# Local attention: weighted sums for two banks of probabilities at a time, with twelve probability tiles

## What was changed

`weigh` is emitted for the odd banks only, each time for the bank before and its own; the ring has twelve tiles; the counts that are waited for are adapted. The pairs stand at the places in the order where the odd banks' blocks stood: banks 0 and 1 of a round behind its eleventh score tile, banks 2 and 3 behind the third score tile of the next round.

```diff
+        SLOTS = 12
-        prob = place("prob", 8 * K, 8, CH)
+        prob = place("prob", 8 * K, SLOTS, CH)
...
-                for u in range(U):
+                for u in range(1, U, 2):
                     at(n + (4 * u + 6.5) / 16, "weigh", n, u)
...
-                pe.wait_ge(prob_ready, 4 * (m + 1))
+                pe.wait_ge(prob_ready, 8 * (m + 1))
...
-                if u == 0 and r >= 1:
+                if u == 1 and r >= 1:
                     pe.wait_ge(ot_copied, r)
-                elif u == 0:
+                elif u == 1:
                     pe.wait_ge(ffs[0].z_ready, NC)
-                for k, (j, queries, part) in enumerate(BLOCKS[c][u]):
-                    for p in range(4):
-                        mm = pe.matmul(ps[32 * p:32 * p + VCOLS, PV, queries], vhalf[:, j, 4 * gg + p, :],
-                                       prob[:, (4 * m + p) % 8, part], start=(u == 0 and k == 0), stop=(u == U - 1),
-                                       skip_group_check=True)
+                for bank in (u - 1, u):
+                    for k, (j, queries, part) in enumerate(BLOCKS[c][bank]):
+                        for p in range(4):
+                            mm = pe.matmul(ps[32 * p:32 * p + VCOLS, PV, queries], vhalf[:, j, 4 * gg + p, :],
+                                           prob[:, (8 * m + 4 * (bank - u + 1) + p) % SLOTS, part],
+                                           start=(bank == 0 and k == 0), stop=(bank == U - 1), skip_group_check=True)
                 mm.then_inc(pv_mm, 1)
...
-                if k >= 8 and p == 0:
-                    act.wait_ge(pv_mm, k // 4 - 1)
-                nc.scalar.activation(prob[:, k % 8, cols], ps[:, ring_bank(step), cols], ACT.Exp).then_inc(prob_ready, 1)
+                if k >= SLOTS and p == 0:
+                    act.wait_ge(pv_mm, (k - SLOTS) // 8 + 1)
+                nc.scalar.activation(prob[:, k % SLOTS, cols], ps[:, ring_bank(step), cols], ACT.Exp).then_inc(prob_ready, 1)
...
-                act.wait_ge(pv_mm, U * (r + 1))
+                act.wait_ge(pv_mm, U // 2 * (r + 1))
```

## What the kernel has to compute

```python
x = x + LN(linear_attention(LN(x)))
x = x + LN(feed_forward_0(LN(x)))
x = x + LN(local_attention(LN(x)))      # 16 heads of 8 features
x = x + LN(feed_forward_1(LN(x)))

def local_attention(x):
    q, k, v = split(x @ Wqkv.T + bqkv)
    # query n sees the keys n - o, o in OFFSETS (0..64, 96, 128, 192)
    scores = q[n] . k[n - o] * scale + pos_bias[o]      # -inf where n - o < 0
    alpha = softmax(scores)                             # over the offsets
    flat = sum over o of alpha * v[n - o]
    return (flat * sigmoid(x @ Wgate.T + bgate)) @ Wout.T + bout
```

## Where the time went without the edit

| | before |
|---|---|
| median of 3 runs | 382.82 us (382.75 to 383.7) |
| the profiled execution | 382.58 us, span of its slowest core 380.8 us |
| spans of the cores | 372.2 to 380.8 us |
| PE busy / PEld busy | 305.6 us (80%) / 241.3 us (63%) |
| DVE / ACT / POOL busy | 197.0 us (52%) / 158.4 us (42%) / 88.9 us (23%) |
| the local attention's rounds | about 200 to 315 us of the span |
| granted clock 236 to 259 us / 259 to 271 us / 271 to 316 us | 0.88 / 0.63 / 0.95 |

### Profiler output for the unedited kernel

How to read it: one execution, slowest core, us unless ns; L and a number is a source line. 1 busy time by engine, 2 the same in 40 slices (tenths; PEclk the granted TensorE clock), 3 DMA queues, 4 the chain that set the end, 5 groups by cost and what they waited for, 6 DMA issues and landing times.

```text
span 380.8 us, 5336 instructions; the slowest of 8 cores (372.2 to 380.8 us)
## 1 busy us (share of the span) xinstructions
PE 305.6 (80%) x1936; PEld 241.3 (63%) x1936; DVE 197.0 (52%) x663; ACT 158.4 (42%) x256; POOL 88.9 (23%) x90
## 2 busy tenths in 40 slices
PE   0699999998399799686948984992599998979992
PEld 0289865587277577475836773881478676758782
DVE  1630103469777658649745761672162205471874
ACT  2255244500165656432207540440144557653760
POOL 2278200222316106230560000000005400420241
PEclk9999999999879899797669996897599999985996
DMA  5779900000000000023332123106322000000000
GB/s 160 183 187 233 196 1 3 0 2 0 2 0 0 3 0 0 0 47 66 58 82 46 36 49 67 16 15 144 73 40 76 2 0 2 0 2 0 1 28 28
DMA packets 41906, 17.56 MB, mean 46 GB/s; under 512 B 30660, under 2 KB 38808, under 8 KB 41880
## 3 DMA queue, kind: packets, MB, share of 16 engines
q1 hardware_dynamic: 37560, 10.22, 13.0%
q0 software_dynamic: 4032, 6.36, 6.7%
q10 hardware_dynamic: 288, 0.65, 0.5%
HBM read 11.94 MB, written 0.55 MB: 33 GB/s over the span
## 4 chain that ended last, share of the span: by engine, by line
PE 54%; DVE 16%; SPq 8%; POOL 6%; issue 6%; DMA 5%; ACT 4%; ACTq 0%; POOLq 0%; DVEq 0%
PE ps L1083 7%; SPq L987 5%; PE ps L91 4%; PE ps L431 4%; PE ps L1090 4%; PE ps L93 3%; PE ps L92 3%; PE ps L1108 3%; PE ps L1060 3%; DVE z L348 3%; DMA dist<-in_dist 3%; POOL hid_lo L790 3%; POOL rstd L274 2%; DVE stats L255 2%; PE ps L695 2%
## 5 line engine op out<-in xcount | busy, mean ns | idle before, releaser
L1167 ACT ACTIVATE prob<-ps 128x512 f32<-128x512 f32 (+2 forms) x64 | 35.7, 559 | 61.3 <-PE ps L1090 60.1
L1217 DVE CUSTOM_DVE_ANT_0 ps<-ps,bias_q 128x224 f32<-128x224 f32 (+6 forms) x128 | 43.9, 398 | 31.4 <-PE ps L1060 30.7
L694 PE MATMUL ps<-hid_hi,h 128*128 128x512 f32 x128 | 53.5, 418 | 1.0 <-POOL hid_lo L790 0.9
L695 PE MATMUL ps<-hid_lo,h 128*128 128x512 f32 x128 | 52.3, 408 | 0.0
L274 POOL TENSOR_TENSOR rstd<-rstd,minus_half 128x4 f32<-128x4 f32 x18 | 18.7, 1036 | 121.8 <-DVE rstd L261 121.8
L1060 PE MATMUL ps<-kcat,q_apart 128*128 128x224 f32 (+6 forms) x128 | 28.2, 316 | 17.2 <-DMA q_apart<-qcat 14.2
L1060 PEld LDWEIGHTS ps<-kcat,q_apart 128*128 128x128 f32 x128 | 22.5, 218 | 21.7 <-DMA q_apart<-qcat 17.0
L1090 PEld LDWEIGHTS ps<-qcat,k_apart 128*128 128x128 f32 x152 | 27.6, 199 | 12.2 <-issue 6.8
L379 PE MATMUL ps<-ident,xn 128*128 128x128 f32 x32 | 8.5, 369 | 31.6 <-DVE xn L280 26.0
L1090 PE MATMUL ps<-qcat,k_apart 128*128 128x256 f32 (+3 forms) x152 | 27.6, 277 | 6.0 <-DMA qcat<-negrow 6.0
L756 ACT ACTIVATE hid_hi<-ps,ff_scale 128x512 fp32r<-128x512 f32 x32 | 22.3, 696 | 22.2 <-PE ps L695 22.2
(11 more groups left out here) (161 smaller groups left out, 675.5 us busy)
## 6 DMA issues: line engine op xcount, KB each, us to landing
h<-in_L_h1t POOLq DMA_DIRECT2D x2, 1024.0 KB, 13.1
h<-in_L_h2t POOLq DMA_DIRECT2D x2, 1024.0 KB, 13.8
q_apart<-qcat SPq DMA_DIRECT2D x32, 64.0 KB, 2.3
k_apart<-kcat SPq DMA_DIRECT2D x16, 88.0 KB, 2.2
bias_k_lo_raw<-bias_by_distance SPq DMA_DIRECT2D x2, 512.0 KB, 13.2
k_apart<-kcat SPq DMA_DIRECT2D x16, 64.0 KB, 2.0
qcat<-negrow SPq DMA_DIRECT2D x64, 2.0 KB, 1.7
x<-in_x SPq DMA_DIRECT2D x2, 256.0 KB, 7.9
```

Source lines behind the costliest of these rows:

```text
L694: pe.matmul(ps[:, bank, :], w[:, k, o * P:(o + 1) * P], hid_hi[i][src][:, k, :], start=(k == 0), stop=False)
L695: return pe.matmul(ps[:, bank, :], w[:, k, o * P:(o + 1) * P], hid_lo[i][src][:, k, :], start=False, stop=(k == NB - 1))
L1167: nc.scalar.activation(prob[:, k % 8, cols], ps[:, ring_bank(step), cols], ACT.Exp).then_inc(prob_ready, 1)
L1217: nc.vector.tensor_tensor_reduce(out=o, in0=o, in1=backwards(bias_q[:, g, 0:cols]), scale=1.0, scalar=-FAR, op0=ALU.add, op1=ALU.max, accu ...
```

## On the chip

The kernel now needs 1.1% less time.

| | before | changed |
|---|---|---|
| median, 8 runs each | 382.05 us (377.97 to 383.7) | 378.0 us (375.83 to 389.29) |
| ratio, 95% interval | | 0.9892 (0.9851 to 0.9934) |
| the profiled execution, its slowest core | 382.58 us, span 380.8 us | 379.09 us, span 377.3 us |

The changed kernel is 1.1% faster, about 4.1 us; by the interval, between 2.5 and 5.7.

The account below looks back on a forecast made before the run. TensorE and the DMA issue queue rearranging queries and keys were taken to bound the kernel in turn. Gains of 0.95 + 0.95 - 0.95 (moves), 1.1 (restarts) and 0.3 (array filling), about 2.35 us, gave 380.5 us, range 378.8 to 382.4.

Parts of the forecast that it names:

- The earlier release: Bank 2's block leaves the path before the sixteenth score tile; each of two key-copy queue stretches is released about 0.95 us earlier.
- The second stretch: From first to second key copies: the second key copies, too, are released about 0.95 us earlier, without bank 2's block before them.
- the first moved block: Bank 2's block joins the one at 233.39 us, free because about 0.84 us fits into 1.42 us of DMA waiting.
- its way to a slower kernel: Double-length blocks delay score products 0.95 us in each of two stretches, lower clock eats the restarts: 384.7 us; chance of slower 0.07.
- The joins: Pairing weighing blocks saves 0.18 us per restart, six of eight on the path: 1.1 us; array filling adds about 0.3 us.
- The second moved block: Bank 2's block moved into the last stretch, where TensorE is full, costs its 0.95 us again.
- The wider ring: Twelve probability tiles leave ScalarE four tiles ahead of a pair, so no new wait was expected there.

## Review

### Why the prediction was right in direction and too small

The forecast was 380.5 us, in a range of 378.8 to 382.4; the kernel took 378.0, below the range. It had been counted from 382.82 us, a gain of 2.3 us with at most 4.0. Measured again along with the changed kernel, the kernel before came out at 382.05 us, so the gain, about 4.1 us, lies at the edge of that range, and 0.8 us of the distance is the starting point. The attention itself gained 3.1 us.

**Main cause.** The gain comes from moving the weighing of bank 2 from before a round's sixteenth score tile into the next round; that of the first round then stands directly in front of a DMA wait. With banks 2 and 3 joined at that place, and nothing else changed but the ring, the attention took 108.7 us and the kernel 378.2 (median of four runs); with the whole change these were 108.9 and 378.0 us, before 112.05 and 382.05. It works in two ways: the key copies that wait for the sixteenth tile start earlier, and the moved block keeps TensorE busy through a gap, so that its clock comes back sooner.

**The earlier release: right.** The prediction said that each of the two stretches before a key copy would shorten by the moved block's 0.95 us. The first, from the first exponential of the attention to the first key copies, went from 21.86 to 20.96 us on the mean of the cores, by 0.90.

**The second stretch: mis-sized, and the step that failed.** From the first to the second key copies it shortened from 34.08 to 32.17 us, by 1.91 and not 0.95. The prediction took the first moved block for free because another 0.84 us fits into 1.42 us of waiting for query copies. The 0.84 us is the time of bank 3's smaller block; bank 2's added 1.50 us there, at half clock (2.34 us for the pair), and filled the wait. The next scores started no later for it, 12.0 us behind the key copies against 11.9. But the step left out what the filling does: the granted clock returned from half to full speed 12.9 us behind the start of the key copies, against 16.6 before. Behind the landing of the query copies TensorE stood at half clock for 0.94 us instead of 4.69 (mean of the cores), and score products that had run at half speed now ran at full. When the same block was weighed almost 9 us earlier, right behind the sixteenth score tile, with the copies released just as early and the wait left open, the clock came back after 15.9 us and the stretch took 33.20 us: 1.03 us of its 1.91 go with the filled gap, and the other 0.87 came without it. Where the clock's changes happen to fall on a core does not explain this: its return took 12.2 to 14.3 us on the 16 cores of the two kernels that filled the gap, and 14.9 to 18.2 us on the 32 cores of the four that did not. The prediction had the clock only in its way to a slower kernel, as a loss. The Trainium skill (TensorE: Matmul & The Clock Gate, "What's actually happening") says: "the default state is throttled, and activity releases the throttle." The traces agree: the clock rose 2.8 to 3.7 us sooner, on the mean of the cores, where TensorE was kept at work.

**The joins: right per join, hidden in the sum.** The prediction counted 0.18 us for each restart saved, on six joins, and 0.3 us more for filling the array at a block's start: 1.4 us. The rows bear out the restart: the bias multiplication takes 0.66 us behind a weighing block and 0.48 elsewhere. And a pair takes 1.85 us where two single blocks of the kernel before take 0.99 each, another 0.13, so 0.31 us for a join:

```profile
302.21 0.99 PE ps L1108 x16
306.43 0.99 PE ps L1108 x16
```

The Trainium skill (TensorEngine Tiling (Array Packing), Key Properties) states that "Changing tiling mode (not just tile) drains the TensorE"; the rows are in keeping with it, as the weighing's matmuls stand in the trace as 128*18 and their neighbours as 128*128, but a drain itself is no row.

Yet joining banks 0 and 1 alone left the attention at 112.08 us. Two things hid the joins. In the second stretch the single block of bank 0 stands in front of a wait for query copies, and the join carries it behind. In the changed kernel all eight cores then wait there, 0.76 us on average; with banks 2 and 3 joined alone none does, and that stretch took 31.73 us instead of 32.17. In the last stretch it is the clock. From the landing of the query copies to the end of the last weighing, cores that spent nearly the same time at half clock compare so:

| us | at half clock | length |
|---|---|---|
| before, core 0 | 3.72 | 43.54 |
| wider ring alone, core 6 | 3.51 | 43.42 |
| banks 0 and 1 joined alone, core 5 | 3.80 | 42.91 |
| banks 2 and 3 joined alone, core 2 | 3.65 | 43.69 |
| changed, core 0 | 3.58 | 42.98 |

An estimate from all 48 cores of the six executions, by a straight line with one slope (0.45 us for each us at half clock) and a constant for each kernel, meets every core within 0.07 us. At equal time at half clock, joining banks 0 and 1 shortens this stretch by 0.67 us against the kernel before, two joins at some 0.3 us, as the rows say; the whole change shortens it by 0.42. In its own execution the kernel with banks 0 and 1 joined happened to spend 5.20 us at half clock there on the mean of the cores, against 4.32 before and 3.73 with the ring alone, and most of the gain was gone.

**The second moved block: about as charged.** The prediction charged it 0.95 us in the full last stretch. At full clock the pair there takes 1.28 us (the changed kernel's core 0) where the single block before takes 0.53 (core 6), so the moved block costs 0.75 us; on cores still at half clock it is 2.34 against 0.84. The last stretch as a whole went from 56.11 to 55.78 us, joins included.

```profile
271.39 0.53 PE L1108 MATMUL ps<-prob,vhalf 128*18 128x128 f32 x16
```

```profile
272.12 1.28 PE L1110 MATMUL ps<-prob,vhalf 128*18 128x256 f32 x32
```

**The wider ring: right.** The prediction expected no new wait on ScalarE. Twelve tiles without any other change gave 0.9983 (0.9948 to 1.0018).

**What stays open.** The attention accounts for 3.1 us of the profiled executions, the spans of the cores over all runs compared for 3.95 (376.15 to 372.20). The rest, 0.8 us, cannot be placed: the attention was measured in one execution of each kernel only, and the parts that the change does not touch vary by more. The second feed-forward has spells of half clock that differ from core to core: on the slowest core of the changed kernel the granted clock was 0.82 from 336 to 375 us, and on its third core 1.00 from 336 to 366, as the windows of the two cores show.

```profile
336.00:375.00 39.00, 33.16 (x152) 27.57 (x151) 22.89 (x51) 18.89 (x29) 7.01 (x6) 0.82 0.03 8
```

```profile
336.00:366.00 30.00, 27.21 (x147) 22.36 (x145) 19.38 (x35) 18.61 (x29) 5.99 (x5) 1.00 0.03 10
```

From the last weighing to the end the six kernels of this study took 62.4 to 64.8 us on the mean of the cores, and two with the same order of work on TensorE 64.70 and 63.62. Core by core this time depends on one spell of half clock some 25 us behind the last weighing: 61.3 to 61.7 us on the 12 cores without it, 62.6 to 62.9 on the 18 where it lasts 3.4 us, 65.7 to 66.1 on the 18 where it lasts 10.2. The 12 cores all belong to the three kernels that join banks 0 and 1 (24 cores). Whether the changed timing makes the spells rarer was not tested by itself.

The range was too narrow as well: the measured ratio alone is uncertain by 0.4%, 1.6 us, and a chain that passes through stretches at half clock can move by a microsecond or more when one spell shortens, as the second stretch and the feed-forward show.

### What to carry to other kernels

When TensorE runs dry between two waits, look for work that another queue waits behind and move it out of that queue's way, into the last gap before dense work starts: here it was free there, and it also brought the clock up for what followed. Before joining small blocks to save restarts, see what each stood in front of; the block that filled a wait here was worth 0.76 us of waiting, a join about 0.3. Price a gap by the granted clock behind it, not by its own length alone. And before comparing stretches of two executions, compare the time that each core spent at half clock in them.

### What the runs showed of the hardware

A gap of only 1.4 to 2.1 us in TensorE's work, behind a longer one of 3.5 to 5.4 us, decided when the clock returned: 12.9 and 13.2 us behind the key copies in the two kernels that filled it, 15.7 to 16.6 us in the four that did not. In all six kernels the records of the eight cores show the granted clock at either half or full speed and nothing between. And the same feed-forward took 61.3, 62.8 or 65.8 us from the last weighing to the end, on one core or another, as a spell of half clock in it was absent, short or long; two kernels whose TensorE does the same work in the same order differ there by 1.1 us on the mean of eight cores.
